# Passages between the stages of a two-layer attention and expert kernel: weights signalled one by one, sums and idle matmuls moved

## The chip, the cores and the metric

The kernel runs on one core of one Trainium2 chip. The metric is device time in microseconds (us) of one execution of the whole program. The core has five engines that run side by side, each with its own order of instructions: TensorE (PE), VectorE (DVE), ScalarE (ACT), GpSimd (POOL) and SyncE (SP). They wait for one another by semaphores. POOL and SP also issue the transfers (DMAs).

## What is computed

Sixteen batches of 112 rows with 256 columns go through two layers. Each layer adds to x a cross attention over 375 context rows (16 heads of 16 columns) and then a mixture of experts. In layer 0 there are 64 experts of width 128, of which a row takes 8, and a shared expert of width 256; in layer 1 there are 8 experts of width 704, of which a row takes 2.

```python
x = x + _L0_xcond_ref(_layernorm(x), ctx_1024, ctx_1024, condB_tau[:, None], fside_BxS2_0, ...)
x = x + _L0_ffn_ref(_layernorm(x), router_w, e_bias, Wg, Wu, Wd, SWg, SWu, SWd)
x = x + _L1_xcond_ref(_layernorm(x), ctx_1024, ctx_1024, condB_tau[:, None], fside_BxS2_0, ...)
x = x + _L1_ffn_ref(_layernorm(x), Wg, W1, W2, W3)

# attention, per head:
scores = (q @ k.T * tau + delta) / sqrt(16); a = softmax(scores); out = a @ v @ Wo.T + bo
# experts:
coef = routing weights (top 8 of 64 by sigmoid and groups, or top 2 of 8 by softmax)
y = sum over chosen experts of coef * (silu(x @ Wg) * (x @ Wu)) @ Wd   (+ shared expert in layer 0)
```

## The kernel before

The five engines' programs are written out by hand, one after the other in the file: what stands first in an engine's program is done first by it. Semaphores alone tie the engines together. The stages follow one another: attention of layer 0 (to about 360 us of the span), its last rows and the route tables (to 390), experts of layer 0 (tiles from 397 to 613), the second half of the shared expert together with the opening of layer 1 (to 692), attention of layer 1 (to 975), its tables (to 1018) and experts of layer 1 (to the end).

**Route tables.** Behind the last batch DVE works out (`tables`) which expert has which rows, in five column pairs `tabc`. PE turns them into rows by 20 recorded small matmuls (`table_rows`), DVE copies these to `tabr` (`table_in`), and all engines read expert numbers and tile counts from there.

**Experts of layer 0** (`experts0` of each engine). Rows sorted by expert form tiles of 128 rows; with these inputs there are 132 tiles of 32 experts, six of the first expert and nine of the second. POOL loads an expert's weights into a ring of eight slots of `ringbuf` (`load`, on its own queue) and passes on each landing by a counter `experts0_ready` (`loaded`). DVE copies the first part of a slot to `staged` (line 1475), evicts the transposed x tile (xT, line 1464) and makes the product h (line 1480). PE runs `xt` (line 861), `gate_up` (873) and `down` (881) for each tile. The shared expert is done in four parts: `shared_up`, `shared_down` on PE (line 590), `shared_products` and `shared_rows` on DVE (lines 1445 and 1452); parts 0 and 1 lie around the tables of layer 0, parts 2 and 3 ahead of layer 1.

**Opening of layer 1.** POOL fetches, for each batch, eight parts of the expert outputs (`gather`, line 1946, into `kept`), DVE adds them in pairs to the residual (`combine`, called as C0 to C3, line 1052), makes mean and variance (MOM, lines 1041 and 1045), POOL makes the reciprocal deviation (`deviation`, lines 1888 and 1890) or the whole normalised rows xn (`normalise`, line 1902), PE transposes xn (XT, line 585) and multiplies on. The list `FIRST_JOBS` is PE's order for this: K, V, Q are projections, ROWi the scores in rows for four heads (line 653), MAXi the transposition of their maxima (661), BO the product of bias rows. DVE makes the maxima of ROWi in `first_maxima` (1066). The list `OPENING_WORK` gives DVE's order in the four steps of the first attention body: MAX for maxima, C0 to C3 and MOM of a later batch. After the opening a body per batch runs: scores transposed (671), exponentials on ACT (1607), products with v (689).

**Experts of layer 1.** Tiles of 128 rows, a ring of two weight slots. `chunks` (line 939) are the eleven gate and up products of a tile; DVE copies the weights from `ringbuf` to `attn_buf` (`stage1`, line 1423), evicts xT (1464) and makes h (1558 to 1561).

`idle(n)` issues n matmuls of the identity with itself into a bank that nobody reads (line 696).

## Time and profile before

| what | us |
|---|---|
| median of three runs | 1279.27 (1276.71 to 1280.62) |
| the profiled execution | 1278.61 |
| its span from the first to the last instruction | 1276.73 |
| PE busy | 1176.5 |
| DVE busy | 836.1 |
| POOL busy | 534.7 |
| ACT busy | 511.3 |

The span is 1.9 us shorter than the time of the same execution. Busy times are sums over the span; engines run side by side, so they don't add up to it. A timeline row gives the start in us from the start of the span, the time from the start of the first to the end of the last of a run of equal instructions, the engine, the line in the kernel, the operation with output and inputs, and their count. A bracket at its end is the time in which the engine stood still before it, with the instruction that ended the wait. A float32 matmul appears as two records on PE.

### The profile page before, as it was taken

To read this page: it belongs to the slowest core of one execution; us is meant where nothing else is said; L and a number is where in the kernel's file an instruction comes from. 1 tells how busy PE (TensorE), PEld (TensorE's weight loads), DVE (VectorE), ACT (ScalarE), POOL (GpSimd) and SP (SyncE) were. 2 spreads that over 40 slices of the span, in tenths; PEclk is the share of its full clock that TensorE was granted. 3 is DMA by queue.
4 is the path that set the end of the run, shared out by engine and by line. 5 is a ranking of instruction groups with operands and counts; after the bars stand their busy time and mean duration, and the time that the engine had idled before them with its cause. 6 is when DMAs were issued, how large, how long until landed. Compare 5 with 4: busy or idle time off the path is not lost.

```text
span 1276.7 us, 38505 instructions
## 1 busy us (share of the span) xinstructions
PE 1176.5 (92%) x12830; PEld 926.0 (73%) x12831; DVE 836.1 (65%) x2657; ACT 511.3 (40%) x1289; POOL 534.7 (42%) x691
## 2 busy tenths in 40 slices
PE   6899999999977999999879999998998999999996
PEld 3566666666646899899546666665666899999995
DVE  3478888887775677666565788888875544444442
ACT  2555555555421444344134555555553122222221
POOL 2136666665572001100557667676522222232332
PEclk9999999999998999999977999999997999999998
DMA  4335455455436678855333333333315114354311
GB/s 127 109 121 175 132 173 163 154 169 175 153 98 192 199 216 256 264 175 170 92 89 95 96 107 103 106 111 96 97 50 196 58 24 109 104 166 109 104 33 29
DMA packets 115810, 165.81 MB, mean 130 GB/s; under 512 B 26448, under 2 KB 96736, under 8 KB 114640
## 3 DMA queue, kind: packets, MB, share of 16 engines
q0 software_dynamic: 22672, 58.41, 17.0%
q1 hardware_dynamic: 46464, 53.43, 13.9%
q10 hardware_dynamic: 46528, 52.06, 12.7%
q8 instruction: 87, 1.43, 0.5%
q14 instruction: 59, 0.48, 0.1%
HBM read 85.99 MB, written 61.66 MB: 116 GB/s over the span
## 4 chain that ended last, share of the span: by engine, by line
PE 47%; DVE 9%; issue 6%; POOL 6%; ACT 2%; DMA 0%; DVEq 0%; POOLq 0%; SPq 0%; ACTq 0%
PE banks L939 12%; PE banks L873 9%; PE banks L947 6%; PE banks L590 5%; PE banks L881 4%; POOL kept L1946 3%; PE banks L861 3%; DVE resid L1052 2%; DVE mx L1066 2%; PE banks L671 2%; PE banks L689 2%; PE banks L696 1%; ACT shared_buf L1607 1%; DVE st L1041 1%; PE banks L653 1%
## 5 line engine op out<-in xcount | busy, mean ns | idle before, releaser
L1066 DVE TENSOR_REDUCE mx<-banks 112x2 f32<-112x750 f32 x256 | 230.8, 934 | 85.8 <-PE banks L653 79.4
L1607 ACT ACTIVATE shared_buf<-banks 125x672 f32<-125x672 f32 x256 | 173.0, 728 | 88.6 <-PE banks L671 84.9
L1932 POOL DMA_INDIRECT xs_d<-xns,idx x160 | 154.4, 965 | 114.4 <-issue 51.0
L1946 POOL DMA_INDIRECT kept<-y_d,yidx x128 | 124.5, 973 | 100.8 <-issue 84.1
L939 PEld LDWEIGHTS banks<-xT,attn_buf 128*128 128x128 f32 x1364 | 157.1, 192 | 3.5 <-DVE xT L1464 2.0
L939 PE MATMUL banks<-xT,attn_buf 128*128 128x128 f32 x1364 | 157.4, 275 | 1.7 <-DVE xT L1464 1.7
L873 PE MATMUL banks<-xT,staged 128*128 128x128 f32 x1064 | 142.6, 277 | 3.8 <-DVE staged L1475 3.1
L873 PEld LDWEIGHTS banks<-xT,staged 128*128 128x128 f32 x1064 | 129.1, 192 | 8.4 <-issue 5.6
L2104 POOL DMA_INDIRECT out<-shared_buf,ids x31 | 53.4, 1721 | 169.8 <-ACT shared_buf L1834 126.8
L590 PE MATMUL banks<-attn_buf,wk 128*128 128x375 f32 x256 | 100.8, 517 | 23.6 <-ACT shared_buf L1607 13.0
L671 PE MATMUL banks<-attn_buf 18*125 18x112 f32 x3072 | 120.9, 287 | 1.5 <-ACT qT L1643 0.9
L671 PEld LDWEIGHTS banks<-attn_buf 18*125 18x125 f32 x3072 | 98.2, 187 | 28.0 <-issue 26.9
L653 PE MATMUL banks<-attn_buf 17*112 17x375 f32 x1024 | 110.2, 497 | 5.2 <-issue 4.4
L689 PE MATMUL banks<-shared_buf,vv 125*17 125x112 f32 x3072 | 101.3, 266 | 8.1 <-DVE mx L1066 7.9
L590 PE MATMUL banks<-wv,attn_buf 128*125 128x256 f32 x384 | 102.3, 393 | 1.3 <-ACT qT L1643 0.7
L590 PEld LDWEIGHTS banks<-attn_buf,wk 128*128 128x128 f32 x256 | 45.0, 195 | 77.0 <-ACT shared_buf L1607 46.7
L689 PEld LDWEIGHTS banks<-shared_buf,vv 125*17 125x17 f32 x3072 | 68.4, 98 | 38.3 <-issue 31.1
L947 PE MATMUL banks<-ringbuf,shared_buf 128*128 x372 | 85.4, 379 | 0.0
L1781 ACT ACTIVATE sgate<-banks 128x128 f32<-128x128 f32 x133 | 36.9, 277 | 119.1 <-PE banks L873 119.1
L1464 DVE COPY xT<-banks 128x256 f32<-128x256 f32 x166 | 70.0, 422 | 17.2 <-DVE yidx_all L1438 7.0
L590 PEld LDWEIGHTS banks<-wv,attn_buf 128*125 128x125 f32 x384 | 69.8, 194 | 13.4 <-issue 2.9
L1558 DVE TENSOR_TENSOR shared_buf<-sgate,banks 128x512 f32<-128x512 f32 x32 | 22.0, 687 | 87.6 <-ACT sgate L1825 87.6
(221 smaller groups left out, 1956.3 us busy)
## 6 DMA issues: line engine op xcount, KB each, us to landing
shared_buf<-xs_d SPq DMA_DIRECT2D x136, 128.0 KB, 2.7
y_d<-shared_buf ACTq DMA_DIRECT2D x132, 128.0 KB, 2.8
ringbuf<-in_we SPq DMA_DIRECT2D x6, 2176.0 KB, 8.5
ringbuf<-in_we POOLq DMA_DIRECT2D x32, 384.0 KB, 4.6
attn_buf<-attn_buf SPq DMA_DIRECT2D x128, 93.8 KB
attn_buf<-in_ctxT ACTq DMA_DIRECT2D x29, 375.0 KB
y_d<-zrow ACTq DMA_DIRECT2D x16, 512.0 KB
xs_d<-zrow ACTq DMA_DIRECT2D x16, 512.0 KB
```

Source lines behind the costliest of these rows:

```text
L590: last = pe.matmul(dst, lhs(k), rhs(k), start=(k == 0), stop=(k == KD - 1))
L653: last = pe.matmul(bank[j][0:Q, 0:S], qT4[rows, u, i, :], kT4[rows, u, i, :], start=True, stop=True, tile_position=(ROW * j, 0))
L671: last = pe.matmul(bank[ROWS_T + j][0:KT, t * Q:(t + 1) * Q], kT4[rows, u, i, t * KT:(t + 1) * KT], qT4[rows, u, i, :], start=True, stop=T ...
L689: last = pe.matmul(bank[OUT_BANK][ROW * j:ROW * j + DV, 0:Q], vv[:, u, t, h * DV:(h + 1) * DV], pT[:, i % 2 * QUAD + j, t * Q:(t + 1) * Q] ...
L873: last = pe.matmul(bank[u % 2][:, j * P:(j + 1) * P], staged0[:, u % 2, (k * 2 + j) * P:(k * 2 + j + 1) * P], xT[:, u % 2, k, :], start=(k ...
L939: last = pe.matmul(dst, weights[:, k * 2 * L.I + c * P:k * 2 * L.I + (c + 1) * P], xT[:, u % 2, k, :], start=(k == 0), stop=(k == KD - 1))
L947: last = pe.matmul(bank[7][:, 0:D], hT[:, u % 2, c * P:(c + 1) * P], ringbuf[:, bass.ds(col + 2 * L.up + c * D, D)], start=(c == 0), stop= ...
L1066: dve.tensor_reduce(mx[:, i % 2, 2 * p:2 * p + 2], banks[0:Q, 2 * p:2 * p + 2, 0:S], AX.X, ALU.max).then_inc(s_max, 1)
L1464: dve.tensor_copy(xT[:, u % 2, :, :].rearrange("p k t -> p (k t)"), src[:, 0:D]).then_inc(s_txe[l], 1)
L1607: act.activation(pT[:, slot:slot + 2, :], banks[0:KT, first_bank:first_bank + 2, 0:ST * Q], ACT.Exp, scale=0.25).then_inc(s_exp, 1)
L1932: pool.indirect_dma_start(xs_d[L.number], bass.IndirectOffsetOnAxis(ap=idx[:, b % 2, k:k + 1], axis=0), rows, None).then_inc(s_scat[b % 2] ...
L1946: pool.indirect_dma_start(yg[:, u, k, :], None, y_d, bass.IndirectOffsetOnAxis(ap=yidx[:, u, k:k + 1], axis=0)).then_inc(s_gat[u][k * 4 // ...
```

## The change

On PE: three and two idle matmuls between the last batch's three output steps of layer 0; a wait for a shared product that DVE makes early, and twelve idle matmuls, ahead of layer 0's `table_rows`; a new order of `FIRST_JOBS` of layer 1, with four idle matmuls (FILL); 40 instead of 48 idle matmuls ahead of layer 1's tables; in layer 1's experts x tile 1 transposed after eight of the eleven chunks of tile 0. On DVE: the sums of shared part 0 (one ahead of `table_in`, three behind it) instead of all behind the slot packing; batch 1's last sums and moments ahead of the first maxima; batch 2's third sum in the first step, its fourth and its moments at the head of the second; in layer 1's experts xT of tile 1 ahead of h of tile 0; a register load one tile earlier. On POOL: the landing of a slot passed on as soon as two later loads are issued; batch 1's deviation two gathers earlier, batch 2's normalisation two gathers earlier; the waits at the end of layer 0's experts in another order.

```diff
@@ -343,4 +343,4 @@
                        ("Q", 1, 6), ("BO", 0, 7), ("ROW1", 0, 0), ("MAX0", 0, 6), ("V2", 1, 5), ("V0", 1, 7), ("MAX1", 0, 6), ("ROW2", 0, 0), ("V1", 1, 4), ("XT", 2, 5), ("MAX2", 0, 6)),
-                      (("XT", 0, 0), ("Q", 0, 1), ("DOWN3", 0, 4), ("V2", 1, 4), ("ROW0", 0, 0), ("V0", 1, 5), ("MAX0", 0, 6), ("ROW1", 0, 0), ("V1", 1, 7), ("MAX1", 0, 6),
-                       ("ROW2", 0, 0), ("XT", 1, 4), ("BO", 0, 7), ("Q", 1, 5), ("MAX2", 0, 6)))
+                      (("XT", 0, 0), ("Q", 0, 1), ("DOWN3", 0, 4), ("V2", 1, 4), ("BO", 0, 7), ("ROW0", 0, 0), ("V0", 1, 5), ("FILL", 4, 4), ("MAX0", 0, 6), ("ROW1", 0, 0),
+                       ("XT", 1, 4), ("Q", 1, 5), ("MAX1", 0, 6), ("ROW2", 0, 0), ("V1", 1, 7), ("MAX2", 0, 6)))
 
@@ -774,2 +774,4 @@
                         idle(3)
+                    else:
+                        idle(3, bank[0])
                     job("O2T", n, 1, bank[4], [(ev["OT"], n + 1)])
@@ -777,2 +779,4 @@
                         idle(2)
+                    else:
+                        idle(2, bank[0])
                     job("OP", n, 1, bank[6], [(ev["O2T"], n + 1)])
@@ -799,3 +803,3 @@
                     if l:
-                        idle(48)
+                        idle(40)
                     if l == 0:
@@ -804,2 +808,4 @@
                         shared_up(1, 1)
+                        pe.wait_ge(s_sh, SH_CREDIT + 3)
+                        idle(12, bank[0])
                         table_rows()
@@ -961,3 +967,5 @@
                 pe.wait_ge(s_wfirst[0], 16)
-                chunks(0, ring[1][:, 0], range(2 * L.whole + 1))
+                chunks(0, ring[1][:, 0], range(8))
+                xt(1, 1, 1, bank[6])
+                chunks(0, ring[1][:, 0], range(8, 2 * L.whole + 1))
                 pe.wait_ge(s_tabi, 2)
@@ -965,3 +973,2 @@
                 col = columns(0, EDGE - 1)
-                xt(1, 1, 1, bank[6])
                 for u in range(1, EDGE):
@@ -1195,4 +1202,4 @@
 
-                OPENING_WORK = ((("MAX", 0), ("C0", 2), ("C1", 2)),
-                                (("MAX", 0), ("C2", 2), ("C3", 2), ("MOM", 2)),
+                OPENING_WORK = ((("MAX", 0), ("C0", 2), ("C1", 2), ("C2", 2)),
+                                (("C3", 2), ("MOM", 2), ("MAX", 0)),
                                 (("MAX", 0), ("C0", 3), ("C1", 3)),
@@ -1275,6 +1282,5 @@
                     extra("C2", base + 1, 1, 1)
-                    first_maxima(0)
                     extra("C3", base + 1, 1, 1)
                     extra("MOM", base + 1, 1, 1)
-                    first_maxima(1)
+                    first_maxima(0)
                     normalise(base + 1, 1)
@@ -1282,4 +1288,5 @@
                     start(SP_ATTN[1])
-                    first_maxima(2)
                     bias()
+                    first_maxima(1)
+                    first_maxima(2)
                     close()
@@ -1322,3 +1329,7 @@
                         shared_products(1, 1)
+                        start(SP_LATE)
+                        shared_rows(0, (0,))
                         table_in()
+                        shared_rows(0, (1, 2, 3))
+                        close()
                     else:
@@ -1488,3 +1499,3 @@
                 dve.wait_ge(s_tabj, 1)
-                start(SP_LATE)
+                start(SP_PACK)
                 for j in range(2):
@@ -1495,5 +1506,2 @@
                 link_signal(after().tensor_copy(packed[:, :, :], packedf[:, :, :]), s_pack, 1)
-                close()
-                start(SP_PACK)
-                shared_rows(0)
                 end = tiles_end(DVE)
@@ -1518,3 +1526,3 @@
                         body(first + u, u % 4, dve.snap(((slots8 >> 3 * u) & 7) * L.cols))
-                        if u == 3:
+                        if u == 2:
                             dve.reg_load(word, packed[0:1, 1, bass.ds(i + 1, 1)])
@@ -1578,3 +1586,6 @@
                 ahead = columns(1, EDGE)
-                for u in range(4):
+                stage1(1, 1, *ahead[0])
+                xT_ev(1, 1, 1, bank[6])
+                h(0, 0)
+                for u in range(1, 4):
                     body(u, u, ahead[u])
@@ -1959,9 +1970,9 @@
                         output_row_numbers(2, 0)
-                        gather(2, 0, 0, 4)
+                        gather(2, 0, 0, 2)
                         deviation(0, base + 1)
-                        gather(2, 0, 4, 4)
+                        gather(2, 0, 2, 6)
                         output_row_numbers(3, 1)
-                        gather(3, 1, 0, 6)
+                        gather(3, 1, 0, 4)
                         normalise(0, base + 2, 2)
-                        gather(3, 1, 6, 2)
+                        gather(3, 1, 4, 4)
                     else:
@@ -2067,3 +2078,5 @@
                     load(expert_of(s), s)
-                for s in range(L.ring):
+                    if s >= 2:
+                        loaded(s - 2, 16)
+                for s in range(L.ring - 2, L.ring):
                     loaded(s, 16)
@@ -2087,3 +2100,3 @@
                 landed = pool.snap(((total + 3) >> 3) * 32 + 32)
-                for done in s_yst + s_xl[0]:
+                for done in s_xl[0] + s_yst:
                     pool.wait_ge(done, landed)
```

POOL, the last two of the eight first weight loads and the first instruction behind them, before (`in_we` are the expert weights, `w0_in0` to `w0_in7` the landings in the eight slots, `tabr` the table of experts):

```order
L2059 TENSOR_LOAD tabr
L2059 ISA x2
L2056 ISA
L2056 DMA ringbuf<-in_we 128x768
L2059 TENSOR_LOAD tabr
L2059 ISA x2
L2056 ISA
L2056 DMA ringbuf<-in_we 128x768
L2070 TENSOR_LOAD tabr [waits w0_in0,w0_in1,w0_in2,w0_in3,w0_in4,w0_in5,w0_in6,w0_in7]
```

The same place after the change:

```order
L2070 TENSOR_LOAD tabr [waits w0_in3]
L2070 ISA x2
L2067 ISA
L2067 DMA ringbuf<-in_we 128x768
L2070 TENSOR_LOAD tabr [waits w0_in4]
L2070 ISA x2
L2067 ISA
L2067 DMA ringbuf<-in_we 128x768
L2083 TENSOR_LOAD tabr [waits w0_in5,w0_in6,w0_in7]
```

The one wait for eight landings behind all loads has become one wait ahead of each load from the fourth on, each for the slot of three loads earlier, and a wait for the last three.

DVE, from the copies of the tables on, before (`swd` products in `banks` are added to `resid`):

```order
L1333 CAST tabr<-banks 1x256 [waits table_rows_mm]
L1335 CAST tabr<-banks 1x4x64
L1492 TENSOR_TENSOR slotw<-tabr,con 1x184 [waits other_tables_in,first_tables_in]
L1492 TENSOR_TENSOR slotw<-tabr,con 1x184
L1494 TENSOR_REDUCE packedf<-slotw 1x46 [waits dve_chain]
L1495 CAST packed<-packedf 1x46 [waits dve_chain]
L1452 TENSOR_TENSOR resid<-banks,resid 112x256 [waits slots_packed,sh_down_mm]
L1452 TENSOR_TENSOR resid<-banks,resid 112x256 [waits sh_ev,sh_down_mm] x3
```

And after:

```order
L1463 TENSOR_TENSOR resid<-banks,resid 112x256 [waits sh_down_mm]
L1344 CAST tabr<-banks 1x256 [waits table_rows_mm]
L1346 CAST tabr<-banks 1x4x64
L1463 TENSOR_TENSOR resid<-banks,resid 112x256 [waits sh_ev,sh_down_mm] x3
L1503 TENSOR_TENSOR slotw<-tabr,con 1x184 [waits sh_ev,other_tables_in,first_tables_in]
```

One of the four sums stands ahead of the table copies now and three stand right behind them; the packing of the slot numbers follows.

PE, opening of layer 1 from the first V product on, before (`wv` gives V, `mx` are maxima, `attn_buf` holds keys, queries and context):

```order
L590 MATMUL banks<-wv,attn_buf 125x256 [waits ctx_in1,sh_ev]
L590 MATMUL banks<-wv,attn_buf 125x256
L653 MATMUL banks<-attn_buf 112x375 [waits delta_in0,k_rows_in,row_max_done,q_rows_in,sh_h]
L653 MATMUL banks<-attn_buf 112x375 x3
L590 MATMUL banks<-wv,attn_buf 125x256 [waits ctx_in1,sh_ev]
L590 MATMUL banks<-wv,attn_buf 125x256
L661 MATMUL banks<-con,mx 4x112 [waits row_max_done,sh_ev]
L653 MATMUL banks<-attn_buf 112x375 [waits row_max_done]
L653 MATMUL banks<-attn_buf 112x375 x3
L590 MATMUL banks<-wv,attn_buf 125x256 [waits ctx_in1,sh_ev]
L590 MATMUL banks<-wv,attn_buf 125x256
L661 MATMUL banks<-con,mx 4x112 [waits row_max_done,max_T_ev]
```

And after (`wo,bqkv` is the bias product, `con 128x128` are the idle matmuls):

```order
L590 MATMUL banks<-wv,attn_buf 125x256 [waits ctx_in1,sh_ev]
L590 MATMUL banks<-wv,attn_buf 125x256
L590 MATMUL banks<-wo,bqkv 112x256 [waits sh_ev,rest1_in]
L590 MATMUL banks<-wo,bqkv 112x256
L653 MATMUL banks<-attn_buf 112x375 [waits delta_in0,k_rows_in,row_max_done,q_rows_in,sh_h]
L653 MATMUL banks<-attn_buf 112x375 x3
L590 MATMUL banks<-wv,attn_buf 125x256 [waits ctx_in1,sh_ev]
L590 MATMUL banks<-wv,attn_buf 125x256
L696 MATMUL banks<-con 128x128 [waits V2_ev]
L696 MATMUL banks<-con 128x128 x3
L661 MATMUL banks<-con,mx 4x112 [waits row_max_done,sh_ev]
L653 MATMUL banks<-attn_buf 112x375 [waits row_max_done]
```

The bias product and the idle matmuls stand ahead of the first transposition of maxima now, and the V product that stood between the first and the second is gone from there.

## Rows read from the trace of the kernel before

**Rows 1.** The page's first part: busy us, share of span, instructions

```profile
PE 1176.5 (92%) x12830; PEld 926.0 (73%) x12831; DVE 836.1 (65%) x2657; ACT 511.3 (40%) x1289; POOL 534.7 (42%) x691
```

**Rows 2.** Five stretches: us, busy per engine, PEclk, DMA, GB/s

```profile
378.00:384.00 6.00, 3.04 (x13) 1.40 (x12) 5.47 (x35) 0.54 (x1) 4.48 (x6) 1.00 0.26 87
384.00:390.00 6.00, 3.02 (x18) 2.08 (x16) 3.04 (x10) 0.59 (x1) 1.33 (x2) 0.50 0.42 126
440.00:460.00 20.00, 19.80 (x154) 18.21 (x152) 13.39 (x44) 8.31 (x25) 0.55 (x1) 1.00 0.64 183
644.00:653.00 9.00, 8.77 (x33) 4.58 (x34) 5.74 (x10) 1.25 (x4) 5.55 (x8) 0.50 0.23 67
668.00:694.00 26.00, 23.01 (x269) 16.20 (x270) 14.70 (x27) 10.02 (x24) 20.49 (x26) 0.74 0.31 83
```

**Rows 3.** PE timeline, tables to experts: start, us, instruction, [wait before]

```profile
383.43 3.09 PE L817 MATMUL banks<-con,tabc 128*1 128x128 f32 x20 [2.96 <-DVE tabc L1416]
389.50 6.00 PE L590 MATMUL banks<-swd,hh 128*112 128x256 f32 x16 [2.98 <-DVE resid L1452]
...
397.74 1.13 PE L873 MATMUL banks<-xT,staged 128*128 128x128 f32 x8 [1.81 <-DVE staged L1475]
400.24 0.44 PE L861 MATMUL banks<-con,shared_buf 128*128 128x128 f32 x2 [1.37 <-DVE resid L1452]
```

**Rows 4.** PE timeline, tables to the last experts

```profile
1004.65 10.96 PE L696 MATMUL banks<-con 128*128 128x128 f32 x96
1015.54 1.92 PE L817 MATMUL banks<-con,tabc 128*1 128x128 f32 x20
...
1018.30 5.18 PE L939 MATMUL banks<-xT,ringbuf 128*128 128x128 f32 x44 [0.47 <-ACT xT L1842]
...
1025.44 4.73 PE L939 MATMUL banks<-xT,attn_buf 128*128 128x128 f32 x40 [1.74 <-DVE xT L1464]
```

**Rows 5.** POOL timeline, first and last of eight weight loads

```profile
388.96 0.61 POOL L2056 DMA_DIRECT2D ringbuf<-in_we  x1 [4.24 <-issue]
...
397.01 0.70 POOL L2056 DMA_DIRECT2D ringbuf<-in_we  x1 [0.60 <-issue]
```

**Rows 6.** DVE timeline, tables to experts

```profile
386.56 0.41 DVE L1333 CAST tabr<-banks 1x256 int32<-1x256 f32 x1 [2.42 <-PE banks L817]
...
388.93 2.02 DVE L1452 TENSOR_TENSOR resid<-banks,resid 112x256 f32<-112x256 f32 x4
...
397.17 0.43 DVE L1475 COPY staged<-ringbuf 128x512 f32 x1 [0.99 <-POOLq L2063]
```

**Rows 7.** Tile ringbuf, first load, then second load

```profile
DMA to landing us min/median/max: 3.3/3.3/3.3
...
DMA to landing us min/median/max: 4.4/4.4/4.4
```

**Rows 8.** PE timeline, opening of the second attention

```profile
655.21 0.92 PE L671 MATMUL banks<-attn_buf 18*125 18x112 f32 x24 [0.87 <-ACT qT L1643]
...
670.19 0.38 PE L585 MATMUL banks<-con,xn 112*128 112x112 f32 x2 [3.41 <-POOL xn L1902]
```

**Rows 9.** DVE timeline, opening of the second attention

```profile
658.63 2.11 DVE L1052 SCALAR_TENSOR_TENSOR resid<-kept,w,resid 112x256 f32<-112x256 f32 x4
...
667.42 0.18 DVE L1045 BATCH_NORM_AGGREGATE mv<-st 112x2 f32<-112x6 f32 x1 [0.17 <-DVE st L1041]
```

**Rows 10.** POOL timeline, opening of the second attention

```profile
667.80 0.23 POOL L1888 TENSOR_SCALAR veps<-mv 112x1 f32<-112x1 f32 x1 [7.37 <-DVE mv L1045]
...
671.57 0.94 POOL L1946 DMA_INDIRECT kept<-y_d,yidx  x1 [0.30 <-issue]
```

**Rows 11.** DVE timeline, tables to the last experts

```profile
1013.69 0.14 DVE L1416 TENSOR_SCALAR tabc<-load 128x1 f32<-128x1 f32 x1
...
1021.14 1.63 DVE L1423 COPY attn_buf<-ringbuf 128x2816 f32 x1 [2.44 <-issue]
...
1024.96 0.42 DVE L1464 COPY xT<-banks 128x256 f32<-128x256 f32 x1
```

2 lines of the change are left out of this document (1 added, 1 removed).

## The prediction

> **What bounds the kernel now.** The page's first part comes first: TensorE (PE) is busy 92% of the span [rows 1], so the only time to win lies where PE waits, or where it runs at half clock. The busy time by stretch tells which. In the first expert layer PE is busy 19.80 of 20 us at granted clock 1.00 [rows 2]: nothing is won there but by starting sooner. Three passages between stages look different: the one from the route tables to the first expert layer (378 to 401 us; clock 0.50 in its second half), the one from that layer to the second attention (644 to 694; clock 0.50, then 0.74) and, by its waits, the one into the last expert layer (1004 to 1026) [rows 2]. Clock 1.00 is 2.4 GHz, 0.50 is 1.2. Next, the timelines of PE, VectorE (DVE) and GpSimd (POOL) in these passages: in each row the bracket tells who is late. What a passage gives is carried to the end if the stage behind it is limited by PE, which both expert layers are.
>
> All sums are made against the profiled execution, 1278.61 us (span 1276.73, 1.9 around it), which is 0.7 under the median of the three runs shown, 1279.27. A measurement of this kernel can tell about 0.3% (3.8 us) from no change.
>
> **Passage 1: route tables to first experts.** (a) PE stands 2.96 us until DVE has the table columns, then takes 3.09 us for the 20 table matmuls, at 0.50 [rows 2, 3]. The same 20 take 1.92 us in the second layer, at full clock behind idle matmuls [rows 4]. The change puts 12 idle matmuls into the 2.96 us hole. One costs 10.96/48 = 0.228 us [rows 4], so twelve take 2.74, against the 2.96 that is free: they end about 0.2 us before the columns are there. If their bank comes free later they would delay the tables by that much; the hole is the cover. Gain 1.17 us at the tables if the clock holds, 0 if not.
>
> (b) POOL issues eight weight loads, the first at 388.96, the last at 397.01, so 8.05/7 = 1.15 us apart [rows 5], and signals none before all are issued. DVE copies slot 0 at 397.17, released by POOL's queue [rows 6]. But the first load landed 3.3 us after its issue (392.3) and the second 4.4 after its own, at 390.1 (394.5) [rows 7]. In the new order POOL issues three loads, waits for slot 0 and signals, issues the fourth, waits for slot 1, and so on. Slot 0 is then signalled at about 392.4 and slot 1 at 394.6, and with 1.2 us from (a) at 391.2 and 393.4. Queued behind POOL's waits are only the later loads: the fourth to eighth go out up to 3 us later. The tile program gives the first expert six tiles and the second nine; 132 tiles lie between about 400 and 613 us, 1.6 us each, so slot 2 isn't read until some 20 us on, and this costs nothing.
>
> The Trainium skill speaks against just this: "DMA: Bandwidth & Descriptors", section "Rules for kernel authors", wants transfers issued early and their semaphores waited for late. By it the last load would be some 3 us late, and if that were on the path the sum would be 3 us smaller; the tile counts say it is not.
>
> (c) DVE then does xT, slot 0, xT, slot 1 and four sums of 2.02 us together (the row of [rows 6] at 388.93 is such a group) before the first product of tile 0, for which PE waits until 400.24 [rows 3]. The sums of the first shared half now stand around the table copies (one before, three behind), so PE's second shared half no longer waits 2.98 us for them [rows 3], and runs while the weights land. The chain slot 1, sums, first product moves as slot 1 does: 397.85 to 393.4, 4.4 us. (d) Not all of it stays. PE, which had 6.00 us of matmuls at 0.50 from 389.50 [rows 3], finishes them sooner and then has holes in front of the first tile. A cold stretch like the one of [rows 2] (3.02 us busy at 0.50 in 6 us) costs half its busy time, 1.5 us; twice that if it lasts over both holes. I take 4.4 - 1.5 = **2.9**, ends 1.4 and 4.5.
>
> The edits to the end of the first attention fill small holes with idle matmuls; DVE and POOL set the pace there: 0, with up to 0.5 either way. The earlier register load on DVE and the other order of POOL's last waits have nothing queued behind them that is late: 0.
>
> **Passage 2: into the second attention.** Between 644 and 653 PE is busy 8.77 of 9 us at 0.50 [rows 2]: at full clock that would be 4.4. It went cold in holes while DVE made sums and maxima. The change puts the bias product and four idle matmuls (0.9 us) ahead of the first maxima's transposition, and the last V product behind two maxima: the same products, in holes. On DVE the last pair of batch 1's sums and its statistics (half of the 2.11 us below, and 0.8) go ahead of the first maxima, so PE gets these up to 1.9 us later; the bias product and the idle matmuls are the cover, and what is left of it is in the lower end. If it holds the clock, the first transposed scores, at 655.21 after a wait of 0.87 [rows 8], come 4.4 - 0.9 = 3.5 us sooner; if not, only the holes are saved, some 1.5.
>
> Batch 2's sums gain more. DVE made two of them at 658.63 (2.11 us for four instructions), the other two only after the next maxima, so its mean and variance stood at 667.42 [rows 9], and POOL waited for them 7.37 us, PE behind it 3.41 (rows at 667.80 and 670.19) [rows 8, 10]. Now three sums come in the first step, the fourth and the moments at the head of the second: two pairs later than 658.63, so 662.9, statistics 0.8, 663.7, less some 3 us from the start: 660.8, 6.6 us sooner. What is late next is POOL: it issued six gathers of batch 3 before that wait and two behind it, now four and four, and a gather takes 0.94 + 0.30 = 1.24 us [rows 10]. So 2.5 of the 6.6 go back: 4.1. From there POOL is 20.49 of 26 us busy [rows 2], without a long wait to the next normalisation, and hands on what it has. PE's own chain gives 3.5. I take **3.8**, ends 1.5 (cold) and 4.6.
>
> **Passage 3: into the last experts.** 48 idle matmuls end at 1015.6, where the table matmuls start, but DVE's last table column is done at 1013.69 + 0.14 = 1013.83 [rows 4, 11]. Forty end at 1015.6 - 8 x 0.228 = 1013.8: gain **1.7**, without a new hole. Then tile 0's products, 5.18 us from 1018.30, and tile 1's at 1025.44 after 1.74 us of waiting for DVE's xT [rows 4], which DVE copied at 1024.96, behind tile 0's product h [rows 11]. Now PE transposes x tile 1 after eight of eleven chunks, and DVE copies xT right behind the staging copy, which ends at 1021.14 + 1.63 = 1022.8: xT is there at 1023.3, before PE's chunks end (1018.30 + 5.18 + 0.38 = 1023.9). Tile 0's h moves 0.5 us back, with a tile of 5 us for cover. Gain **1.6**. Together 3.3, ends 1.7 and 3.4; every tile behind is PE's, so it reaches the end.
>
> **Sum.** 2.9 + 3.8 + 3.3 = 10.0 from 1278.61 is 1268.6; from the median, 1269.3. Forecast: 1269.0, between.
>
> **The rivals.** *Half clock takes part of it back.* Both earlier passages gain by shortening chains on other engines, so PE waits elsewhere. Speaking for it: the clock read 0.50 in the stretch behind a wait of 2.96 us [rows 2, 3]. Then passage 1 gives 1.4, passage 2 1.5 to 2.5, passage 3 3.3: 6 to 7 us, 1272 (1271 to 1275). The Trainium skill has this as a rule ("TensorE: Matmul & The Clock Gate", section "HAM oscillation"): bursts with waits between them start cold again. The trace agrees in that one place.
>
> *The clock holds better than I take it.* 668 to 694 has 0.74 with PE 23.01 us busy [rows 2]. If the better-fed opening keeps it at 1.00, up to a quarter of that, 6 us, goes as well where PE sets the pace; against it, DVE and POOL pace the attention. 1259 to 1264.
>
> *It doesn't do what it says in the first two passages.* The weights are signalled sooner but PE is held by something hidden so far (the second shared half, the x tiles), and POOL's loop takes up the opening's gain before the attention ends; only passage 3's 3.3 stays, or part of it: 1275.4 to 1277.
>
> *Slower.* One mechanism: POOL hands over batch 3's normalised rows only after its four gathers; if PE gets to that transposition early it waits there, the clock falls to 0.50, and the attention runs on cold. 17 us of PE work at half clock cost 8.5. It decides from where the cold stretches are some 28 us longer than before: 14 us lost, against 10 won, gives 1283 and more. Against it: in the trace before, PE recovers full clock later in the same stage, as its mean of 0.74 already in 668 to 694 shows.
>
> **How the numbers follow.** Forecast (1265 to 1271) 0.53; half clock takes part back 0.18; clock holds better 0.10; only passage 3 0.13; slower 0.06. Faster than 1275.4: the first three, 0.81; within 0.3%: 0.13; slower: 0.06. The range must hold 8 in 10: forecast, the half-clock case, and half of the better one, 0.53 + 0.18 + 0.05, with a little of the edge of the fourth: 1262 to 1275.5.
>
> **What would show it right or wrong.** In the changed profile: the 20 table matmuls in about 1.9 us; DVE's copy of slot 0 near 391 and PE's first tile body (the second transposition pair, 400.24 before) near 395.8; the first transposed scores near 655.2 - 2.9 - 3.5 = 648.8; POOL's wait of 7.37 us down to about 3; the last layer's first products near 1018.3 - 8.4, and the 1.74 us wait behind them gone. The distance from those products to the end must be the old one less 1.6. It is wrong if the table matmuls still take 3 us, if PE waits in front of tile 0 for something else, or if the attention's length from the first transposed scores to the tables grows by what was won ahead of it.

## The result, and the profile after

Over 20 runs each, the changed kernel has a median of 1275.87 us (1273.12 to 1285.27) and the kernel before 1281.34 us (1272.94 to 1289.27). The ratio is 0.9957, 95% interval 0.9938 to 0.9976: 5.5 us faster, 3 to 8 by the interval. The forecast was 1269.0 in a range of 1262 to 1275.5: right sign, about half the size, 0.4 us outside the range. (Of before, the first three runs had shown 1279.27; the longer series lies 2 us higher.)

The profiled execution after took 1275.19 us (span 1273.3), 3.4 under that of before. First the page's engine shares; then, for the first 60 us, the stretch, its length, the busy time of PE, its weight loads, DVE, ACT and POOL, the granted clock (0.91 here), the DMA share and GB/s.

```profile
PE 1178.8 (93%) x12856; PEld 929.5 (73%) x12857; DVE 836.6 (66%) x2657; ACT 512.0 (40%) x1289; POOL 535.7 (42%) x691
```

```profile
0.00:60.00 60.00, 45.10 (x448) 27.80 (x449) 22.80 (x47) 20.88 (x49) 11.20 (x21) 0.91 0.37 107
```

The same stretch of the kernel before:

```profile
0.00:60.00 60.00, 43.59 (x459) 27.43 (x461) 23.74 (x49) 22.30 (x51) 11.17 (x21) 1.00 0.36 107
```

This is the first lesson of the two traces: in the first attention, whose bodies the change doesn't touch, the clock was 0.91 here against 1.00, and the execution after was 2.0 us late by the fourth batch. Across all the traces of this study the tables of layer 0 begin anywhere between 381.9 and 389.9 us. So two single traces may not be subtracted from end to end. Stages are compared from their own beginning, and over several kernels that have the same code in the stage.

**Passage 1, PE after** (timeline; last brackets are waits):

```profile
384.20 1.92 PE L823 MATMUL banks<-con,tabc 128*1 128x128 f32 x20
386.04 4.08 PE L590 MATMUL banks<-swd,hh 128*112 128x256 f32 x16
...
393.22 1.13 PE L879 MATMUL banks<-xT,staged 128*128 128x128 f32 x8 [2.66 <-DVE staged L1486]
396.29 0.69 PE L867 MATMUL banks<-con,shared_buf 128*128 128x128 f32 x2 [1.94 <-DVE resid L1463]
396.77 1.91 PE L879 MATMUL banks<-xT,staged 128*128 128x128 f32 x8
```

The table matmuls (20 records, so ten float32 matmuls) take 1.92 us instead of 3.09, the shared half behind them starts without its 2.98 us of waiting, and the first tile's products come 9.0 us after the tables instead of 14.3 [rows 3]. But the waits in front of them and behind them have grown, to 2.66 and 1.94 us from 1.81 and 1.37 [rows 3], and the products of tile 1 take 1.91 us where those at full clock take 1.06. DVE's copies of the slots and the clock of the next 6 us:

```profile
392.64 0.43 DVE L1486 COPY staged<-ringbuf 128x512 f32 x1 [1.03 <-POOLq L2074]
...
393.89 0.43 DVE L1486 COPY staged<-ringbuf 128x512 f32 x1 [0.48 <-POOLq L2074]
```

```profile
396.00:402.00 6.00, 5.71 (x26) 5.33 (x27) 2.97 (x12) 0.94 (x3) 1.79 (x3) 0.55 0.84 238
```

**Passage 2 after.** First DVE, then POOL, then PE (timelines):

```profile
654.95 3.23 DVE L1059 SCALAR_TENSOR_TENSOR resid<-kept,w,resid 112x256 f32<-112x256 f32 x6
659.14 0.94 DVE L1073 TENSOR_REDUCE mx<-banks 112x2 f32<-112x750 f32 x1 [0.96 <-PE banks L653]
660.00 1.00 DVE L1059 SCALAR_TENSOR_TENSOR resid<-kept,w,resid 112x256 f32<-112x256 f32 x2
661.14 0.43 DVE L1048 BATCH_NORM_STATS2 st<-resid 112x6 f32<-112x256 f32 x1
661.74 0.18 DVE L1052 BATCH_NORM_AGGREGATE mv<-st 112x2 f32<-112x6 f32 x1 [0.17 <-DVE st L1048]
...
692.33 0.41 DVE L1097 TENSOR_SCALAR xn<-resid,mv,rstd 112x256 f32<-112x256 f32 x1 [7.28 <-POOL rstd L1901]
```

```profile
662.12 0.23 POOL L1899 TENSOR_SCALAR veps<-mv 112x1 f32<-112x1 f32 x1 [8.83 <-DVE mv L1052]
...
691.15 0.26 POOL L1899 TENSOR_SCALAR veps<-mv 112x1 f32<-112x1 f32 x1
```

```profile
605.80 1.06 PE L879 MATMUL banks<-xT,staged 128*128 128x128 f32 x8
...
650.21 1.62 PE L671 MATMUL banks<-attn_buf 18*125 18x112 f32 x24 [0.49 <-ACT mT L1625]
...
665.06 0.63 PE L585 MATMUL banks<-con,xn 112*128 112x112 f32 x2
...
692.88 0.60 PE L585 MATMUL banks<-con,xn 112*128 112x112 f32 x2 [3.38 <-DVE xn L1097]
...
702.46 0.92 PE L671 MATMUL banks<-attn_buf 18*125 18x112 f32 x24
```

The same places before, PE and then POOL (tile 131, the second transposition of batch 0, body 2; POOL's second deviation of batch 0):

```profile
609.82 1.06 PE L873 MATMUL banks<-xT,staged 128*128 128x128 f32 x8
...
695.97 0.38 PE L585 MATMUL banks<-con,xn 112*128 112x112 f32 x2 [0.42 <-DVE xn L1090]
...
702.71 0.92 PE L671 MATMUL banks<-attn_buf 18*125 18x112 f32 x24
```

```profile
694.22 0.27 POOL L1888 TENSOR_SCALAR veps<-mv 112x1 f32<-112x1 f32 x1
```

The opening's waits have moved. PE's 3.41 us for batch 2's rows (665.06 now) [rows 8] are gone; instead, 27.8 us later in body 1, PE stands 3.38 us before it can transpose batch 0's rows for the second norm. DVE had waited 7.28 us for POOL's reciprocal deviation, and POOL, after 8.83 us of standing, worked from 662.12 to 691.15 with no pause above 0.82 us. Behind PE's wait the clock is down:

```profile
690.00:700.00 10.00, 6.87 (x63) 4.36 (x64) 6.35 (x11) 2.55 (x6) 7.39 (x11) 0.57 0.23 69
```

**Passage 3, PE after:** the tables start when DVE has them, and the products of tile 1 (1022.12) follow without the 1.74 us of [rows 4].

```profile
1014.13 1.92 PE L823 MATMUL banks<-con,tabc 128*1 128x128 f32 x20
1015.98 0.44 PE L867 MATMUL banks<-con,shared_buf 128*128 128x128 f32 x2
1016.89 3.84 PE L945 MATMUL banks<-xT,ringbuf 128*128 128x128 f32 x32 [0.47 <-ACT xT L1853]
...
1022.12 5.08 PE L945 MATMUL banks<-xT,attn_buf 128*128 128x128 f32 x44
```

Passage lengths of every kernel run here, each worked out from two start times of its trace: (A) first table matmul of layer 0 to the first product of tile 4 (after: 403.99 - 384.20; tiles are counted from 0), (B) first product of tile 131 to the first transposed scores of layer 1 (650.21 - 605.80), (C) from there to those of body 2 (702.46 - 650.21), (D) body 14 to the first table matmul of layer 1, (E) from there to tile 1's first product. Ratios are against the kernel before in runs on the same chip.

| kernel | ratio of times (95%) | A | B | C | D | E |
|---|---|---|---|---|---|---|
| before | 1 | 22.4 | 45.4 | 47.5 | 63.3 | 9.9 |
| after | 0.9957 (0.9938 to 0.9976) | 19.8 | 44.4 | 52.2 | 62.6 | 8.0 |
| p1_only | 0.9980 (0.9952 to 1.0008) | 19.5 | 45.8 | 50.6 | 61.3 | 9.9 |
| p2_only | 1.0013 (0.9986 to 1.0039) | 22.8 | 44.3 | 50.7 | 61.0 | 9.9 |
| p3_only | 0.9994 (0.9964 to 1.0024) | 22.2 | 45.3 | 50.1 | 59.3 | 8.0 |
| no_opening | 0.9948 (0.9921 to 0.9975) | 19.5 | 45.6 | 47.5 | 61.0 | 8.4 |
| dev_early | 0.9923 (0.9895 to 0.9951) | 20.0 | 44.6 | 47.1 | 62.8 | 8.5 |
| gathers_ahead | 0.9916 (0.9884 to 0.9947) | 20.0 | 44.1 | 43.9 | 59.3 | 8.1 |
| hold_clock | 0.9953 (0.9930 to 0.9976) | 19.9 | 44.0 | 48.1 | 62.4 | 8.0 |
| before_dev | 0.9969 (0.9945 to 0.9993) | 22.6 | 45.4 | 44.4 | 61.0 | 9.9 |
| before_gathers | 0.9963 (0.9937 to 0.9990) | 22.0 | 44.5 | 43.7 | 64.2 | 9.9 |
| p2_gathers | 0.9938 (0.9914 to 0.9962) | 23.9 | 41.5 | 47.4 | 66.4 | 9.9 |
| keep_warm | 0.9926 (0.9901 to 0.9951) | 17.6 | 41.6 | 51.9 | 62.9 | 8.0 |
| rows_first | 0.9921 (0.9895 to 0.9947) | 17.8 | 43.8 | 52.5 | 62.9 | 8.3 |
| no_idle12 | 0.9947 (0.9915 to 0.9979) | 21.6 | 41.5 | 48.0 | 64.8 | 8.0 |
| best | 0.9911 (0.9877 to 0.9946) | 16.4 | 44.6 | 47.1 | 62.8 | 8.0 |
| best_dev | 0.9926 (0.9904 to 0.9948) | 16.4 | 45.0 | 47.8 | 64.8 | 8.0 |

Kernels with edits on top of the changed one are compared with it through these ratios. The upper ends of dev_early, gathers_ahead, keep_warm, rows_first, best and best_dev (0.9946 to 0.9951) lie below its middle, 0.9957, but within its interval: gains over the changed kernel are read from the middles and are none of them clear of the noise by themselves.

### The profile page after: what moved, and what is told of

Same layout as the page of the kernel before. It is cut to its first block, busy times and chain, and to the rows that moved or that the text cites. A ratio compares the mean times of both kernels' runs of the same rounds, so it can differ in the third digit from the quotient of the medians.

```text
span 1273.3 us, 38557 instructions
## 1 busy us (share of the span) xinstructions
PE 1178.8 (93%) x12856; PEld 929.5 (73%) x12857; DVE 836.6 (66%) x2657; ACT 512.0 (40%) x1289; POOL 535.7 (42%) x691
## 4 chain that ended last, share of the span: by engine, by line
PE 49%; DVE 9%; issue 6%; POOL 5%; ACT 2%; DMA 1%; DVEq 0%; POOLq 0%; SPq 0%; ACTq 0%
PE banks L945 12%; PE banks L879 9%; PE banks L953 6%; PE banks L590 6%; PE banks L887 4%; PE banks L867 3%; PE banks L671 3%; POOL kept L1957 2%; PE banks L689 2%; DVE mx L1073 2%; DVE resid L1059 2%; ACT shared_buf L1618 1%; POOL xs_d L1943 1%; DVE st L1048 1%; PE banks L661 1%
## 5 line engine op out<-in xcount | busy, mean ns | idle before, releaser
L953 PE MATMUL banks<-ringbuf,shared_buf 128*128 x372 | 85.4, 379 | 0.0
L887 PE MATMUL banks<-ringbuf,shared_buf 128*128 x264 | 79.3, 382 | 0.0
```

The source lines that it names most:

```text
L887: pe.matmul(bank[6 + u % 2][:, 0:D], hT[:, u % 2, 0:P], ringbuf[:, bass.ds(col + 2 * L.up, D)], start=True, stop=True).then_inc(s_dn[0], 1)
L953: last = pe.matmul(bank[7][:, 0:D], hT[:, u % 2, c * P:(c + 1) * P], ringbuf[:, bass.ds(col + 2 * L.up + c * D, D)], start=(c == 0), stop= ...
```

## The experiments

The theory after the result: passage 1 gains what was forecast and loses some of it to half clock; passage 3 gains; passage 2 gains nothing, because POOL sets the pace there and the change put two more gathers on its path. The rival: all three parts gain their share, and half clock takes it back elsewhere.

**One part of the change at a time.** p1_only, p2_only and p3_only are the kernel before with the hunks of one passage; no_opening is the changed kernel without those of passage 2 (but with the new order of POOL's last waits).

> The kernel before with passage 1's part of the change alone (idle matmuls around the last batch's output steps and ahead of the tables of layer 0, the sums of shared part 0 around the table copies, each weight landing passed on while later loads are issued, the register load). Theory, from the trace after: the first product of tile 0 comes 5.3 us sooner measured from the tables, 2.6 us are left by tile 4 because the clock falls to 0.50 in the holes ahead of the first tiles, and this 2.6 goes on to the opening of layer 1; its time is 1 to 2.6 us under before, since the opening may absorb part of it. Rival (weights were not the bound): tile 4 no sooner than before, no difference in time.

Measured 0.9980. A is 2.9 us shorter, and 2.4 to 2.9 in the other kernels with this part and nothing added to it. The time goes the same way (2.5 us by the ratio, 1.3 by the medians), but its interval reaches 1.0008, so it isn't shown by the time alone.

> The kernel before with the opening of layer 1 alone (order of PE's first jobs with four idle matmuls, DVE's sums, POOL's gathers, the order of POOL's last waits). Theory: the first transposed scores come 2 to 3 us sooner after the last tile of layer 0, and body 1 gives nearly all of it back, because POOL makes the reciprocal deviation of batch 0's second norm only behind its gathers: by body 2 less than 1 us is left, time within 1 us of before. Rival (prediction as made): 3.8 us are still there at body 2 and in the time.

Measured 1.0013, between 1.8 us faster and 5 us slower: the 3.8 us that were forecast are excluded. B is 1 us shorter. B + C, from tile 131 to body 2, is 95.0 us, inside the 92.9 to 96.5 of the four with the old order throughout (before, p1_only, p3_only, no_opening).

> The kernel before with passage 3 alone (40 idle matmuls, x tile 1 transposed inside tile 0's products, xT ahead of h). Theory: 1.7 us at the tables and 1.6 to 1.9 at tile 1's first product, measured from body 15, all of it in the time: 3.3 us under before. Rival: the shorter idle chain lets the clock fall ahead of the tables, which costs 1 us or more of it: 2 us under before or less.

Measured 0.9994, interval 0.9964 to 1.0024, so the 3.3 us (0.26%) are neither shown nor excluded by the time. In its trace both terms are there: E is 8.0 against 9.9, and D is 59.3. D varies between executions by how long the clock is down at its start. That time is worked out from the mean granted clock over D. With 6.8 us of half clock D is 61.0 with 48 idle matmuls (p2_only, before_dev) and 59.3 with 40 (p3_only, gathers_ahead): 1.7 less. With 10, 17 and 24 us it is 0.3, 1.1 and 1.6 less on average.

> The changed kernel with the opening of layer 1 as it was before, the other parts kept. Theory (the opening's part brings nothing as it stands): the changed kernel's time within 1.5 us, 4 to 7 us under before. Rival (the opening's part does bring some of its 3.8 in the whole, the parts need one another): 2 us or more slower than the changed kernel.

Measured 0.9948 against 0.9957 with the opening's part: 1 us faster without it, so the theory holds in the middle; the interval leaves room for 2 us slower and 5 us faster. B + C is 93.1 against 96.7.

**Where passage 2's gain went.** In body 1 of layer 1, on POOL:

```diff
# dev_early, before_dev
+                    if b == 1:
+                        deviation(1, n - 1)
                     if in_layer(b, 4):
                         gather(b + 4, b % 2, 1, 3)
-                    if in_layer(b, -1):
+                    if b > 1:
                         deviation(1, n - 1)
```

and in the opening, on POOL:

```diff
# gathers_ahead (p2_gathers; before_gathers likewise from 6 and 2)
-                        gather(3, 1, 0, 4)
+                        gather(3, 1, 0, 8)
                         normalise(0, base + 2, 2)
-                        gather(3, 1, 4, 4)
```

> The changed kernel, and in body 1 of layer 1 POOL makes the reciprocal deviation of batch 0's second norm ahead of three gathers instead of behind them. Theory (this wait gives the opening's gain back): PE's wait of 3.38 us ahead of the transposition of batch 0's second rows falls under 1 us, the clock stays at 1.00 around it, body 2 comes some 3 to 4 us sooner and the time is 2 to 4 us under the changed kernel's. Rival (POOL's gathers as a whole are the pace): the wait only moves, to batch 4's rows or to body 2, and body 3 comes no sooner than in the changed kernel (within 0.5 us).

Measured 0.9923, 4 us under the changed kernel by the ratios. The wait ahead of batch 0's second transposition is gone; one of 3.12 us stands ahead of batch 3's rows, which POOL hands over late:

```profile
689.51 0.60 PE L585 MATMUL banks<-con,xn 112*128 112x112 f32 x2 [3.12 <-POOL xn L1913]
```

So the wait has moved, as the rival says, but body 3 still comes sooner, 111.9 us after tile 131 instead of 116.8, which the rival excluded. POOL is late for more than one step, and this order costs less: C 47.1 instead of 52.2.

> The changed kernel with all eight gathers of batch 3 issued ahead of batch 2's normalisation on POOL instead of four ahead and four behind. In the trace after POOL stands 8.83 us there, and four gathers take 5.0. Theory (the four gathers behind that normalisation are what took passage 2's gain: from there POOL runs without a long wait to batch 0's second deviation in body 1): the deviation comes about 5 us sooner after batch 2's normalisation (29.0 us in the trace after, now 24), PE's wait of 3.38 us behind it falls under 1 us, the time is 2 to 4 us under the changed kernel's. Rival (POOL is paced by PE and DVE there): the 29 us stay, or PE's wait stays, and the time is that of the changed kernel within 1 us.

Measured 0.9916, 5 us under the changed kernel by the ratios. POOL in gathers_ahead:

```profile
664.59 0.25 POOL L1899 TENSOR_SCALAR veps<-mv 112x1 f32<-112x1 f32 x1
...
677.93 0.24 POOL L1899 TENSOR_SCALAR veps<-mv 112x1 f32<-112x1 f32 x1 [0.73 <-DVE mv L1052]
...
689.52 0.26 POOL L1899 TENSOR_SCALAR veps<-mv 112x1 f32<-112x1 f32 x1
```

From batch 2's deviation to batch 0's second one it is 24.9 us (689.52 - 664.59), against 29.0 in the changed kernel (691.15 - 662.12). The same with the old order, in p3_only:

```profile
666.78 0.23 POOL L1892 TENSOR_SCALAR veps<-mv 112x1 f32<-112x1 f32 x1 [7.30 <-DVE mv L1046]
...
693.40 0.26 POOL L1892 TENSOR_SCALAR veps<-mv 112x1 f32<-112x1 f32 x1
```

26.6. This distance hardly varies: 26.4 to 26.6 in the four traces with two gathers behind (before, p1_only, p3_only, no_opening), 29.0 to 29.3 in the six with four behind and no other edit on POOL (after, p2_only, hold_clock, keep_warm, rows_first, no_idle12). The difference is the two gathers, 2 x 1.24 us [rows 10]. With none behind it is 24.4 to 25.9, in which up to 1.44 us of waiting for DVE is contained. PE's wait of 3.38 us is gone in gathers_ahead and the clock behind it is up:

```profile
692.86 0.36 PE L585 MATMUL banks<-con,xn 112*128 112x112 f32 x2
```

```profile
690.00:700.00 10.00, 9.32 (x146) 6.36 (x138) 6.89 (x13) 5.72 (x15) 7.26 (x11) 1.00 0.31 103
```

Is it POOL or the clock? Body 0 to 2 in the changed kernel and in best (further down), with the granted clock ahead of the last two columns:

```profile
650.21:702.46 52.25, 44.83 (x529) 28.93 (x529) 30.04 (x54) 21.85 (x48) 33.82 (x43) 0.74 0.32 91
```

```profile
645.79:692.85 47.06, 43.44 (x528) 28.57 (x528) 30.36 (x54) 21.14 (x48) 32.54 (x42) 0.75 0.35 96
```

At nearly the same clock the stretch is 5 us shorter with all gathers ahead. So in these two traces half clock alone does not explain what passage 2 lost.

> The kernel before with the earlier deviation of body 1 alone. Theory (POOL's order in body 1 costs the kernel before as well, unless a cold stretch of PE happens to hide it): 1 to 4 us under before. Rival (the deviation matters only behind the new opening): same as before within 1 us. If it gains as much as the same edit gains on the changed kernel, the new opening is worth nothing by itself; if it gains less by 2 us or more, the opening's gain was real and was hidden behind POOL.

Measured 0.9969, 4 us by the medians and 1 to 7 by the interval: POOL's order was late in the kernel before too. The same edit moves the changed kernel by 0.9923/0.9957, as much, which by the expectation speaks for an opening that is worth nothing by itself.

> The kernel before with all eight gathers of batch 3 ahead of batch 2's normalisation on POOL (six before), nothing else. Theory (POOL's chain from that normalisation to batch 0's second deviation sets the passage): the chain takes 24 to 25 us instead of 26.4 to 26.6, last tile to body 2 some 1 to 3 us shorter than the 92.9 to 96.5 of the kernels with the old order, time 1 to 3 us under before. Rival (the gathers aren't on the path in the old order): no difference.

Measured 0.9963 (0.9937 to 0.9990), 5 us: two gathers moved in the old order are worth about as much as the whole change. The chain on POOL is 24.4 us (687.48 - 663.12), and body 2 comes 88.2 us after tile 131, against 92.9 to 96.5: more than the expected 1 to 3.

> The kernel before with the new opening and all eight gathers ahead. Theory (the opening's order gains, but POOL's two moved gathers took it): 2 to 5 us under before, and 1 to 3 us under the old opening with all gathers ahead. Rival (the order of PE and DVE is worth nothing, only the gathers count): same time as the old opening with all gathers ahead, within 1 us.

Measured 0.9938, against 0.9963 without the new opening: 3 us better by the ratios, 1 by the medians, and the intervals overlap. In the traces body 2 comes 88.8 us after tile 131, against 88.2 without. Whether the opening's order is worth anything once POOL is out of the way is not settled.

**How much of body 1's loss is the clock.** hold_clock fills PE's wait:

```diff
+                                if l and b == 1 and j == "XT2":
+                                    wait(pe, *prev)
+                                    idle(15, bank[k])
                                 job(j, n + r, (u + r) % 2, bank[k], [prev], ...)
```

> The changed kernel with fifteen idle matmuls (3.4 us) on PE in body 1 of layer 1, ahead of the transposition of batch 0's second rows, where PE waits 3.38 us in the trace after. It splits what this place costs. Theory A (the wait itself, which POOL sets, and behind it the half clock, cost about the same): the transposition comes as late as before relative to POOL's deviation, the clock stays at 1.00 there, and from that transposition to body 2's first transposed scores it takes 6.8 us instead of 9.6, so 2.8 us under the changed kernel at body 2; time 1 to 3 us under it. Rival B (only the wait counts, POOL and DVE pace the rest): body 2 no sooner, time that of the changed kernel.

PE in hold_clock:

```profile
690.01 3.53 PE L696 MATMUL banks<-con 128*128 128x128 f32 x30
693.54 0.38 PE L585 MATMUL banks<-con,xn 112*128 112x112 f32 x2
...
700.28 0.92 PE L671 MATMUL banks<-attn_buf 18*125 18x112 f32 x24
```

6.7 us from the transposition to body 2's scores, against 9.6 in the changed kernel (702.46 - 692.88): theory A in the trace, 2.8 us of that place are the clock. POOL's deviation stands as late as in the changed kernel after batch 2's (29.0 us), so the filling leaves POOL's part alone. The time, 0.9953, doesn't resolve it.

**Passage 1's give-back.** keep_warm, rows_first and no_idle12 (the two loops are shortened here):

```diff
# keep_warm, PE
+                for _ in range(11): pe.matmul(bank[1][:, 0:P], ident, ident, ...)
                 gate_up(0, 0)
+                for _ in range(8): pe.matmul(bank[1][:, 0:P], ident, ident, ...)
# rows_first, DVE
+                shared_rows(1)
                 for u in range(2):
                     xT_ev(0, u, u, bank[2 + u])
                     stage(u, u, slots[u] * L.cols)
-                shared_rows(1)
                 h(0, 0)
# no_idle12, PE
-                        pe.wait_ge(s_sh, SH_CREDIT + 3)
-                        idle(12, bank[0])
                         table_rows()
```

> The changed kernel with eleven idle matmuls on PE ahead of the first product of the first expert tile and eight behind it, in the holes of 2.66 and 1.94 us. Theory (the clock takes back 2.7 of the 5.3 us that the weights gain): clock 1.00 from 384 to 410, the first product no later, and tile 4 some 2.5 us sooner measured from the first product (9.3 instead of 10.8 us or more); time 1.5 to 2.7 us under the changed kernel's. Rival (tiles 1 to 4 are held by DVE's sums and copies, not by the clock): the distance stays at 10.8 and so does the time.

Measured 0.9926, 4 us under the changed kernel by the ratios. The clock stays up, and tile 4 comes 8.9 us after the first product (A less 8.7) instead of 10.8. A itself is 2.2 us shorter, so about half of the 4 us in the time is not seen in this passage, and may be noise:

```profile
396.00:402.00 6.00, 5.69 (x41) 4.76 (x40) 5.10 (x22) 2.04 (x7) 1.09 (x2) 1.00 0.91 306
```

> The changed kernel with DVE's four sums of shared part 1 ahead of the first two slot copies instead of behind them; DVE stands idle there for 2.3 us in the trace after. Theory (the sums stand between the second slot and the first product): PE's wait of 1.94 us behind the first tile's products falls to 0.5, tile 1 comes 1.5 us sooner from the tables, clock falls for a shorter time or not at all, time 1 to 3 us under the changed kernel's. Rival: the sums come after PE's second shared half, push both slot copies back by as much as they free, and tile 1 stays where it is.

Measured 0.9921, A 17.8 (1.9 less): DVE's idle time takes the sums, the first product comes 0.9 us later, tile 1 0.4 us sooner (1.5 were expected), tile 4 1.9. PE's wait of 1.94 us is gone, so the theory holds in kind. But its granted clock over A is 0.90 against 0.83 in the changed kernel, so clock and sums aren't separate here. In best, which has both this edit and idle matmuls, A is 16.4 at clock 1.00, against 17.6 in keep_warm, also at 1.00: the sums' place alone is 1.2 us, the clock 2.2.

> The changed kernel without the twelve idle matmuls and the wait ahead of layer 0's tables. Theory (they hold the clock for the tables): the 20 table matmuls take 3.0 us again instead of 1.92, and the second shared half behind them 4 to 6 us; the first product of tile 0 comes 1.1 us later, measured from the last table column. Rival: it costs nothing by tile 4, because the clock that fell ahead of the tables has risen again by the first tiles, which then run warm: tile 4 as soon as in the changed kernel or up to 1 us sooner. Time within 1.5 us of the changed kernel's either way.

A is 21.6, so the twelve idle matmuls, with the wait ahead of them, are worth 1.8 us there in this one trace. The tables took 3.57 us, more than the expected 3.0. PE without them:

```profile
388.45 3.57 PE L821 MATMUL banks<-con,tabc 128*1 128x128 f32 x20 [3.01 <-DVE tabc L1425]
391.96 4.86 PE L590 MATMUL banks<-swd,hh 128*112 128x256 f32 x16
```

The time, 0.9947, does not show it: 1.8 us is under what ten runs resolve.

**Together.** best takes gathers_ahead, rows_first, and fourteen idle matmuls ahead of the first product; best_dev adds dev_early.

> The changed kernel with three of the tried edits together: all eight gathers of batch 3 ahead of batch 2's normalisation, DVE's sums of shared part 1 ahead of the first two slot copies, and fourteen idle matmuls on PE while the first weights land. Theory: table to tile 4 in 16 to 17.5 us (19.8 in the changed kernel), last tile of layer 0 to body 2 of layer 1 in 85 to 88 us (96.7), time 8 to 12 us under the changed kernel, 1264 to 1268. Rival (the gains overlap or are given back in the attention): no better than the best of the three alone, 1270.

> As the kernel with the three edits, and batch 0's deviation ahead of the three gathers in body 1 as well. Theory (with the gathers ahead POOL is no longer late there): no further gain, within 1 us. Rival (POOL's order still holds PE in body 1): 1 to 3 us more.

best has 0.9911 (median 1266.71 of 6 runs), best_dev 0.9926 (1270.51). A is 16.4, 6 us under before. But in both traces body 0 to 2 took 47 to 48 us, not gathers_ahead's 43.9, and the granted clock over that stretch was 0.75 in best against 0.84 in gathers_ahead, so the gains did not add: best is level with gathers_ahead within the intervals. Why the clock fell for longer there was not tested. Of the expectation for best, A came true; tile 131 to body 2 took 91.7 us, not 85 to 88, and the time is some 6 us under the changed kernel by the ratios, not 8 to 12. best_dev shows no further gain; with these intervals 1 to 3 us more are not excluded.

## Why the prediction was half right

- **The tables (a): right.** 1.92 us, as forecast from [rows 4]; without the idle matmuls (no_idle12) 3.57.
- **The weights (b, c): right.** Slot 0 is copied 8.4 us after the tables' start instead of 13.7, slot 1 9.7 instead of 14.4, PE goes on behind the first tile's products 12.1 us after it (396.29) instead of 16.8 (400.24): 4.7, forecast 4.4. (The prediction calls 400.24 the first product of tile 0; by [rows 3] that is at 397.74, and 400.24 is the transposition behind it. The sum is not touched by this.) The fourth to eighth load went out up to 2.6 us later, measured from the tables, and no copy of a slot behind the second waited for them in the trace after. So it cost nothing here to go against the rule of the Trainium skill ("DMA: Bandwidth & Descriptors", "Rules for kernel authors") to issue early and wait late.
- **The give-back (d): right in kind.** Forecast 1.5, measured 4.7 - 2.6 = 2.1. A is 22.6 on average in the six traces with the old passage 1 and 19.8 in the six with the new one and nothing added to it: the term of 2.9 measured 2.9. By tile 131 the same traces are 4.0 us apart (226.3 and 222.4 from the tables), 1.1 more. That may be the earlier register load, which the prediction put at 0; it was not tested by itself.
- **Passage 2: the step that failed.** The term of 3.8, with 1.5 as its lower end, measured nothing (p2_only 1.0013; no_opening level with the changed kernel). What failed is the path behind the moved sums: 2.5 us off 6.6 for two gathers, and from there POOL "hands on what it has". Three pieces were wrong.
  - First, the start. 3.5 us were taken on the clock holding. The eleven traces with the new opening give B 41.5 to 45.0 (mean 43.6) against 44.5 to 45.8 (mean 45.3) in six with the old, so 1.7 on average, near the lower end given. The full gain came in three of eleven only (p2_gathers, keep_warm, no_idle12). In these three the granted clock is 1.00 over all of B, in the other eight 0.86 to 0.92.
  - Second, DVE's sums. The fourth sum was costed right behind the third, but each step begins with the first half of its maxima, and that waits for PE's scores (0.96 us of waiting and 0.94 of work at 659.14). Batch 2's moments came 8.5 us after the maxima ahead of them (661.74 - 653.25) instead of 10.5 (667.42 - 656.93): 2.0 sooner, not 3.6.
  - Third, and this decides: the 2.5 us for the two gathers were rightly counted, but against 6.6, where there were 3.6. Batch 2's moments stood 51.2 to 55.9 us after tile 131's first product (mean 54.1) in the six traces with the new opening and four gathers behind, and 57.5 to 58.0 (mean 57.7) in the four with the old order. The two gathers took 2.6 of it on POOL, so batch 0's second deviation came 1.0 us sooner on average (mean 83.7, 81.0 to 85.4, against 84.6, 84.4 to 85.0). In the pair after and before alone it came 1.0 later (85.4 against 84.4). At body 2 it is 0.3: B + C has a mean of 94.2 in five of the six (hold_clock, with its filling, left out), and 94.5 in the four.
- **What is late next** was named as POOL and then not followed to its end: the prediction looked for its next wait at batch 3's rows; it came at batch 0's second deviation, the next one on POOL.
- **The prediction's own signs** said so: POOL's wait of 7.37 us, to fall to about 3, rose to 8.83, since two gathers fewer stood ahead of it and the moments came less early. And the attention, from the first transposed scores to the tables, grew from 360.3 to 363.9 us (1015.54 - 655.21, 1014.13 - 650.21), although its end was made shorter.
- **Passage 3: right in the trace,** 1.9 (E) and 0.3 to 1.7 (D, at equal clock), forecast 1.6 and 1.7. Its time alone was not resolved.
- **The sum** without passage 2 is 2.9 + 3.3 = 6.2 (7.3 with the 4.0 that passage 1 shows at tile 131); measured 5.5, 3 to 8 by the interval.
- **The rivals.** "Half clock takes part of it back" came nearest (6 to 7 us, 0.18), and its mechanism is seen after 396 and after 690 us. The mechanism of the slower rival (PE early, POOL late, clock falls) happened as well, at another step, and cost 2.8 us for the clock instead of 14. It happens with the old order too: p1_only and p3_only have PE's wait there (3.38 and 2.49 us), while the trace of before, on which the prediction stood, showed 0.42, and no_opening 0.45. In all four PE transposes 86.2 to 86.7 us after tile 131; in the two without the wait it had come there late itself (from 668 to 694 the clock was 0.74 in before [rows 2] and 0.87 in p1_only). The price lies behind it: 9.7 and 9.3 us to body 2's scores with the wait, 6.7 without. A wait that one trace doesn't show may be there in the next. The rule of the Trainium skill ("TensorE: Matmul & The Clock Gate", "HAM oscillation") that bursts behind waits start cold agrees with these traces: 0.57 from 690 to 700 with the 3.38 us, 1.00 in gathers_ahead where the wait is gone.
- **The range** missed by 0.4 us. Part of that is the base: 6.2 off the profiled execution is 1272.4, inside it, but off the median of 20 runs, 1281.34, it is 1275.1, near the 1275.87 measured. The rest is passage 2's lower end of 1.5, which left no room for a gain of zero. That the other terms nearly add up to the time is in part luck: the interval of the result is 5 us wide.

## What to carry to other kernels

When a step is moved ahead of a queue of work on an engine, follow that engine's whole chain to the next point where others wait for it, and look for its idle time ahead of the moved step: POOL stood 8.83 us there, and the four gathers that now stand behind the wait were worth some 5 us ahead of it, by the middles of the ratios. Compare two traces stage by stage, each from its own beginning, and over several kernels with the same code in the stage; in a kernel whose clock goes down and up, a single end-to-end difference of 3 us says nothing. Where a part makes an engine finish sooner, fill its new holes or give it other work in them: here passage 1 was worth 2.9 us as made, and 6 with its holes closed and the sums moved, both read from the traces.

## What the runs showed of the hardware

- The same code took different times by how long the clock was down. The stretch from body 14 to the last tables took 61.0 to 66.4 us with 48 idle matmuls and 59.3 to 64.8 with 40. For the 23 us from 964 on, the granted clock was 0.66 in the changed kernel's trace and 0.85 in p3_only's:

```profile
964.00:987.00 23.00, 20.29 (x250) 14.23 (x250) 11.13 (x37) 8.66 (x20) 5.98 (x12) 0.66 0.74 270
```

```profile
964.00:987.00 23.00, 18.79 (x292) 12.95 (x295) 12.55 (x46) 9.75 (x24) 6.38 (x13) 0.85 0.67 248
```

- Twenty runs of one kernel spread by 12 us (after: 1273.12 to 1285.27) and 16 us (before: 1272.94 to 1289.27). That the clock's stretches make this spread was seen in single traces (2 us in the first attention, some 4 in passage 2, 2 to 5 in the last tables' passage), not tested by itself.
